# Second attention of a fused block: scores with spread keys, products in the ring banks, dense work between them

**Profiler page.** How to read it: one execution, slowest core, us unless ns; L and a number is a source line. 1 busy time by engine, 2 the same in 40 slices (tenths; PEclk the granted TensorE clock), 3 DMA queues, 4 the chain that set the end, 5 groups by cost and what they waited for, 6 DMA issues and landing times.

```text
span 1964.0 us, 29707 instructions
## 1 busy us (share of the span) xinstructions
PE 1823.4 (93%) x11680; PEld 1493.5 (76%) x11680; DVE 1290.8 (66%) x1954; ACT 860.1 (44%) x1496; POOL 989.6 (50%) x708
## 2 busy tenths in 40 slices
PE   6689999999999999999999999999769888988877
PEld 5568888878888878888887888877657776777766
DVE  4897767677677676777667776776555665465542
ACT  4335434434444443444444444444445554554621
POOL 6446565665666655665565656653123323423330
PEclk9899999999999999999999999999779888988989
DMA  5123232332332323222323223223121121312311
GB/s 175 57 73 91 88 93 77 89 106 88 97 93 83 91 78 113 89 88 85 94 86 103 85 90 97 86 73 102 44 84 55 52 64 61 115 45 65 110 34 43
DMA packets 77321, 164.09 MB, mean 84 GB/s; under 512 B 8832, under 2 KB 9088, under 8 KB 76160
## 3 DMA queue, kind: packets, MB, share of 16 engines
q1 hardware_dynamic: 77184, 162.21, 26.7%
HBM read 153.78 MB, written 8.39 MB: 83 GB/s over the span
## 4 chain that ended last, share of the span: by engine, by line
PE 74%; DVE 14%; ACT 4%; issue 3%; POOL 3%; DMA 1%; POOLq 0%; SPq 0%; ACTq 0%; DVEq 0%
PE ring L414 21%; PE ring L415 20%; PE ring L416 20%; PE att L563 4%; PE att L483 2%; ACT sT L709 2%; PE att L414 2%; PE att L416 2%; PE att L415 1%; DVE sc L1122 1%; POOL w_lo L1362 1%; PE att L550 1%; DVE pT L1124 1%; DVE s_max L1113 1%; DVE sc L1114 1%
## 5 line engine op out<-in xcount | busy, mean ns | idle before, releaser
L1362 POOL TENSOR_TENSOR w_lo<-raw,w_hi 128x512 fp32r<-128x512 f32 (+1 forms) x472 | 698.0, 1492 | 579.3 <-ACT w_hi L709 579.0
L414 PE MATMUL ring<-act_hi,w_hi 128*128 128x512 f32 x1200 | 490.4, 409 | 36.4 <-POOL w_lo L1362 14.7
L415 PE MATMUL ring<-act_hi,w_lo 128*128 128x512 f32 x1200 | 479.6, 400 | 0.0
L416 PE MATMUL ring<-act_lo,w_hi 128*128 128x512 f32 x1200 | 478.3, 399 | 0.0
L709 ACT ACTIVATE w_hi<-raw 128x512 fp32r<-128x512 f32 (+1 forms) x472 | 310.6, 677 | 86.2 <-PE ring L416 42.6
L414 PEld LDWEIGHTS ring<-act_hi,w_hi 128*128 128x128 f32 x1200 | 233.5, 195 | 91.7 <-issue 17.4
L414 PE MATMUL ring<-o_hi,w_hi 128*128 128x512 f32 x704 | 280.1, 398 | 14.9 <-DVE o_lo L1079 9.1
L1362 POOL TENSOR_TENSOR q_lo<-roping,q_hi 128x512 fp32r<-128x512 f32 x128 | 166.2, 1298 | 243.1 <-ACT q_hi L709 243.1
L415 PE MATMUL ring<-o_hi,w_lo 128*128 128x512 f32 x704 | 276.6, 393 | 0.0
L416 PE MATMUL ring<-o_lo,w_hi 128*128 128x512 f32 x704 | 275.8, 392 | 0.0
L416 PEld LDWEIGHTS ring<-act_lo,w_hi 128*128 128x128 f32 x1200 | 232.2, 194 | 51.3
(11 more groups left out here) (120 smaller groups left out, 2652.4 us busy)
## 6 DMA issues: line engine op xcount, KB each, us to landing
raw<-in_stream SPq DMA_DIRECT2D x232, 320.0 KB, 2.9
raw<-in_stream SPq DMA_DIRECT2D x240, 256.0 KB, 2.6
raw<-in_xT SPq DMA_DIRECT2D x16, 256.0 KB, 2.6
y_T<-y_acc SPq DMA_DIRECT2D x4, 1024.0 KB, 4.9
raw<-y_T SPq DMA_DIRECT2D x16, 256.0 KB, 2.9
x<-in_xT SPq DMA_DIRECT2D x16, 256.0 KB, 4.1
out_T<-x SPq DMA_DIRECT2D x4, 1024.0 KB, 4.4
roping<-in_idx SPq DMA_DIRECT2D x1, 768.0 KB, 6.8
```

What stands on the lines that cost most here:

```text
L414: nc.tensor.matmul(out, w[0], x[0], start=start, stop=False)
L415: nc.tensor.matmul(out, w[1], x[0], start=False, stop=False)
L416: return nc.tensor.matmul(out, w[0], x[1], start=False, stop=stop)
L1362: return nc.gpsimd.tensor_tensor(out, whole, f(hi), ALU.subtract)
```

**Timings so far.**

- Time, median of 3 runs: 1967.95 us (1964.6 to 1970.37)
- Profiled execution: 1965.95 us, span 1964.0 us
- TensorE matmuls busy: 1823.4 us (93%), 11680 of them
- VectorE, ScalarE, GpSimd busy: 66%, 44%, 50%
- Chain that ended last, by engine: PE 74%, DVE 14%, ACT 4%, issue 3%, POOL 3%, DMA 1%

**Task.**

```python
def _L0_attn_ref(x, w_q, w_k, w_v, w_o):          # the second attention
    HEADS, D_K = 32, 16
    def proj(w):
        y = jnp.einsum('bsd,ed->bse', x, w)
        return y.reshape(B, S, HEADS, D_K).transpose(0, 2, 1, 3)
    q, k, v = (proj(w_q), proj(w_k), proj(w_v))
    scores = jnp.einsum('bhqd,bhkd->bhqk', q, k) / jnp.sqrt(jnp.float32(D_K))
    attn = jax.nn.softmax(scores, axis=-1)
    out = jnp.einsum('bhqk,bhkd->bhqd', attn, v)
    out = out.transpose(0, 2, 1, 3).reshape(B, S, HIDDEN)
    return jnp.einsum('bse,oe->bso', out, w_o)
...
x = x + _L0_attn_ref(_L0_cond_ref(x, mask, pos, itok, ...), ...)
x = x + _L0_ffn_ref(_L0_cond2_ref(x, itok, ...), ...)
```

**Patch.**

- The keys of the second attention are stored with each sequence's 32 columns at the start of a 128-column block that is otherwise zero (`k2_hi`, `k2_lo`, zeroed once by GpSimd). A window of 128 columns at 96*b puts sequence b's keys at columns 32*b, so that the four sequences add up in one PSUM area without gaps, with 64 columns moved for each matmul (both heads' parities, one sequence) in place of 128. A unit issues 192 score matmuls in place of 96.
- VectorE turns the scores straight from PSUM, in two halves; ScalarE's copies are gone.
- The products of a unit go to the four ring banks, so `att` holds scores alone. `pv` opens all four banks at once, each when its last use was freed.
- TensorE's order in a unit becomes: products of the unit before, all scores, turn of the values, dense work, projections of queries, keys and values of the next unit, dense work. The other engines follow; routed logits leave their bank before the rest of the routing.

```diff
-    o += [("sq", 0), ("sk", 0)]
+    o += [("sq", 0), ("sk", 0), ("sv", 0)]
     for u in range(UNITS):
         c, hb = divmod(u, KC)
-        o += [("sv", u)]
         if u == 0:
-            o += [(n, STEPS - 1) for n in ("ho", "y0", "y1", "y2", "y3")]
+            o += [(n, STEPS - 1) for n in ("ho", "y0", "y1", "y2", "y3")] + [("svT", u)]
             o += [(f"b{j}", CHUNKS - 1) for j in range(KC)]
+        else:
+            o += [(f"pv{b}", u - 1) for b in range(BANKS)] + [("svT", u)]
         if c:
             o += [[("out0", c - 1), ("out1", c - 1)],
                   [("R0", c - 1), ("A0", c - 1), ("L0", c - 1)],
-                  [("G0", c - 1), ("m0", c - 1)],
+                  [("G0", c - 1)],
                   [("R1", c - 1), ("A1", c - 1), ("L1", c - 1)]][hb]
-        o += [("svT", u)]
         if u < UNITS - 1:
-            o += [("sq", u + 1), ("sk", u + 1)]
+            o += [("sq", u + 1), ("sk", u + 1), ("sv", u + 1)]
         if c and hb == 0:
             o += [("out2", c - 1), ("out3", c - 1)]
         if c > 1 and hb == 0:
@@ -83,7 +84,8 @@
         if c > 1 and hb == 1:
             o += [(f"f{j}", c - 2) for j in range(KC)]
         if c and hb == 2:
-            o += [("m1", c - 1), ("m2", c - 1), ("m3", c - 1)]
+            o += [(f"m{j}", c - 1) for j in range(KC)]
+    o += [(f"pv{b}", UNITS - 1) for b in range(BANKS)]
...
-USE, PIECE_OF, PIECES, FINAL = {}, {}, [], []
-for _n, _name in enumerate(ORDER):
-    USE[_name] = _n % BANKS, _n // BANKS
+USE, FREED, LAST, PIECE_OF, PIECES, FINAL = {}, {}, {}, {}, [], []
+_bank, _uses, _frees, _last = 0, [0] * BANKS, [0] * BANKS, [None] * BANKS
+for _name in ORDER:
+    _bank = 0 if _name[0] == "pv0" else _bank
+    _frees[_bank] += _name[0][:2] != "pv"
+    USE[_name], FREED[_name], LAST[_name] = (_bank, _uses[_bank]), _frees[_bank], _last[_bank]
+    _uses[_bank] += 1
+    _last[_bank] = _name
+    _bank = (_bank + 1) % BANKS
...
+            k2_hi, k2_lo = (sb(n, [P, TILES, 4 * P], F32R, second) for n in ("k2_hi", "k2_lo"))
...
-        ring = [ctx.enter_context(nc.psum_tensor(f"ring{b}", [P, CT], F32)) for b in range(BANKS)]
+        banks = ctx.enter_context(nc.psum_tensor("ring", [P, BANKS, CT], F32))
+        ring = [banks[:, b, :] for b in range(BANKS)]
...
+        def spread(k):
+
+
+            return k[:, :, :].rearrange("p a (b x) -> p a b x", b=4)[:, :, :, 0:T]
+
+        def by_sequence(bank):
+            return bank[:, :].rearrange("p (a b t) -> p a b t", a=TILES, b=4)
+
+        def half(x, h):
+
+            return x[:, 2 * h:2 * h + 2, :, :, :].rearrange("p r a q t -> p (r a q) t")
 
...
-                b, n = USE[name]
-                if n:
-                    pe.wait_ge(ring_free[b], n)
+                if LAST[name] is not None:
+                    taken(LAST[name])
                 if name in PIECE_OF:
                     pe.wait_ge(lo_ok, ready(PIECE_OF[name]))
-                return ring[b]
+                return ring[USE[name][0]]
...
-            def scores2(u, q):
+            def scores2(u):
+
 
                 for which in ("sq", "sk"):
                     taken((which, u))
-                if q:
-                    pe.wait_ge(s_evac, soft2(u, 0) * 4 + 4)
-                elif u:
-                    pe.wait_ge(o2_ok, u * 4)
+                if u:
+                    pe.wait_ge(s2_out, u * 2)
                 else:
                     pe.wait_ge(o_ok, STEPS * 4)
                 for t in range(TILES):
-                    for i, (k, x) in enumerate(((k_hi, q2_hi), (k_lo, q2_hi), (k_hi, q2_lo))):
-                        for r in range(GROUP):
-                            ins = nc.tensor.matmul(att[:, r, tile(t)], k[quarter(r), tile(t)], x[quarter(r), q, tile(t)],
-                                                   start=i == 0, stop=i == 2)
-                ins.then_inc(s_full, 1)
+                    for b in range(4):
+                        tokens = slice(t * P + b * T, t * P + b * T + T)
+                        for i, (k, x) in enumerate(((k2_hi, q2_hi), (k2_lo, q2_hi), (k2_hi, q2_lo))):
+                            for r in range(GROUP):
+                                ins = nc.tensor.matmul(att[:, r, t * 2 * T:(t + 1) * 2 * T],
+                                                       k[quarter(r), t, 96 * b:96 * b + P], x[quarter(r), :, tokens],
+                                                       start=b == 0 and i == 0, stop=b == 3 and i == 2)
+                ins.then_inc(s2_full, 1)
 
             def values2(u):
+                out = [opened((f"pv{b}", u)) for b in range(BANKS)]
                 pe.wait_ge(p_ok, soft2(u, 1) + 1)
-                pe.wait_ge(s_evac, soft2(u, 1) * 4 + 4)
                 taken(("svT", u))
                 for t in range(TILES):
-                    heads = slice(t * GROUP, (t + 1) * GROUP)
                     for q in range(2):
-                        for i, (v, p) in enumerate(((v2_hi, p_hi), (v2_lo, p_hi), (v2_hi, p_lo))):
+                        for i, (v, p) in enumerate(((v2_hi, p2_hi), (v2_lo, p2_hi), (v2_hi, p2_lo))):
                             for b in range(4):
-                                ins = nc.tensor.matmul(att[:, b, tile(t)], v[q][quarter(b), t, :],
-                                                       p[q][quarter(b), heads, :],
+                                ins = nc.tensor.matmul(out[b][:, tile(t)], v[q][quarter(b), t, :],
+                                                       p[quarter(b), :, t, q, :],
                                                        start=q == 0 and i == 0, stop=q == 1 and i == 2)
-                ins.then_inc(pv2_full, 1)
+                                if (t, q, i) == (TILES - 1, 1, 2):
+                                    full((f"pv{b}", u), ins)
...
-                values2(u - 1) if u else values(STEPS - 1)
-                proj2("sv", u)
+                if u:
+                    values2(u - 1)
+                scores2(u)
                 if u == 0:
                     for which in ("ho", "y0", "y1", "y2", "y3"):
                         wo(which, STEPS - 1)
-                if c and hb == 0:
-                    out2(0, c - 1)
-                if c and hb == 1:
-                    logits(0, c - 1)
-                if c and hb == 2:
-                    turn_gates(0, c - 1)
-                if c and hb == 3:
-                    logits(1, c - 1)
-                scores2(u, 0)
+                taken(("sv", u))
+                turn(("svT", u), lambda t: v_f[:, tile(t)])
                 if u == 0:
                     lora_o(CHUNKS - 1)
                 if c and hb == 0:
+                    out2(0, c - 1)
                     out2(1, c - 1)
-                if c and hb == 1:
-                    down(0, c - 1)
+                if c and hb in (1, 3):
+                    logits(hb // 2, c - 1)
+                    down(hb // 2, c - 1)
+                    turn_logits(hb // 2, c - 1)
                 if c and hb == 2:
-                    base(0, 0, c - 1)
-                    up(0, 0, c - 1)
-                if c and hb == 3:
-                    down(1, c - 1)
-                scores2(u, 1)
-                if c and hb == 1:
-                    turn_logits(0, c - 1)
-                if c and hb == 3:
-                    turn_logits(1, c - 1)
-                taken(("sv", u))
-                turn(("svT", u), lambda t: v_f[:, tile(t)])
+                    turn_gates(0, c - 1)
                 if u < UNITS - 1:
-                    proj2("sq", u + 1)
-                    proj2("sk", u + 1)
+                    for which in ("sq", "sk", "sv"):
+                        proj2(which, u + 1)
...
             def keys_out(u):
-                copy(k_hi[:, :], full(("sk", u))[:, :]).then_inc(k2_hi_ok, 1)
+                if u == 0:
+                    act.wait_ge(zeroed, 6)
+                copy(spread(k2_hi), by_sequence(full(("sk", u)))).then_inc(k2_hi_ok, 1)
                 refill("sk", u)
 
             def attention_out2(u):
-                act.wait_ge(pv2_full, u + 1)
+                for b in range(BANKS):
+                    full((f"pv{b}", u))
                 for r in range(4):
                     copy(of_pair(o_hi, u % KC, r), by_pair(r)).then_inc(o2_hi_ok, 1)
...
                 if u == 0:
-                    attention_out(STEPS - 1)
+                    for which in ("ho", "y0", "y1", "y2", "y3"):
+                        refill(which, STEPS - 1)
                 else:
                     attention_out2(u - 1)
-                values_f("sv", u)
-                refill("sv", u)
+                turned_values(u)
+                exponent(soft2(u, 0), half(sc2, 0), HD2 ** -0.5)
                 if u == 0:
-                    for which in ("ho", "y0", "y1", "y2", "y3"):
-                        refill(which, STEPS - 1)
                     hidden_o(CHUNKS - 1)
-                if c and hb == 0:
-                    residual_hi(0, c - 1)
-                    refill("out0", c - 1)
```

(161 more changed lines are left out.)

72 lines of the change are left out of this document (25 added, 47 removed).

**Predicted.** No engine alone bounds the second attention; TensorE does most work but stops for ScalarE and VectorE chains. Terms -40 - 10 - 30 + 45 + 5 = -30 us gave 1937 us, range 1893 to 1972.

**Effect.** New time over old: 1.0317, so slower.

| | before | after |
|---|---|---|
| Median | 1966.43 us | 2028.74 us |
| Range of 4 runs | 1964.6 to 1970.37 | 2026.11 to 2033.44 |
| Span and granted clock of the profiled execution | 1964.0 us, 0.952 | 2024.3 us, 0.926 |

The change makes the kernel slower: ratio 1.0317, 95% interval 1.0289 to 1.0344. The forecast was 1937 us, faster.

What follows compares the result with a forecast made beforehand.

Steps and rivals of the forecast that it cites:

- The price of a matmul: Second attention's scores: 96 more matmuls in each of 16 units, 29 ns per instruction whatever its columns, cost 45 us.
- The clock: TensorE in the second attention: a granted clock, 7 to 9 tenths in most slices, falls less often, saving about 30 us.
- The waits: TensorE's stops in the second attention: about 40 of the window's 62 us go, and 10 more in the first units.
- The four banks at once: Opening all four banks at once in the second attention adds perhaps 5 us of waits.
- The other side named: Second attention: TensorE still idles on softmax, clock stays low, doubled matmuls cost nearer twice 45 us; about 1990 us; slower 0.19.

**Why the prediction was wrong.**

**Main cause.** The change doubles the score matmuls of a unit from 96 to 192, a matmul costs the same with 64 columns as with 128, and the new order puts all of them right behind the 96 products, in a block in which TensorE drops to half its clock. Scores took 52.4 us before and 153.0 us after, +100.6 us, while everything else together gained 40 us (waits 29 us, a first score 11 us earlier, products 9 us, against 9 us more of dense work). Of the 100.6 us, 1536 more matmuls at the old 34.1 ns make 52.4 us, and the rise of all 3072 from 34.1 to 49.8 ns makes 48.2 us. On the chip: with the old order and every score matmul split in two, the kernel took 39.3 us more than before; with the new order and half the score matmuls it took 16.7 us less than before.

**The price of a matmul** was read rightly: the forecast took 29 ns for each instruction and none for its columns, 45 us in all, and with every score matmul split in two in the old order the kernel took 39.3 us more (the scores alone 47.6 us more, the waits 20.9 us less). It was mis-sized for the new order, where it applies at half the clock: 54 ns for 2549 of the 3072, 100.6 us instead of 45 us. The Trainium skill, page "TensorEngine Tiling (Array Packing)", section "Instruction Overhead", says that each matmul has an overhead of about 60 cycles, so that one with a single column takes as long as one with 60. The traces go further: four row-packed matmuls took 112 ns together at 2.4 GHz (median), 28 ns each, with 64 and with 128 columns alike, both above those 60. Counted as cycles of TensorE's clock, 60 would be 25 ns at 2.4 GHz and 50 ns at 1.2 GHz, an estimate from that page; 28 and 54 ns were measured.

**The clock is the step that failed.** The forecast credited 30 us for a clock that falls less often, because TensorE would wait less. Instead the granted clock fell from 0.952 to 0.926 over the whole execution, and from 0.86 to 0.80 from the first score on. Some of the credit came (products 70.5 to 61.9 us, dense work and turns 253 to 249 ns a matmul), but the scores lost 48.2 us by their pace. The argument looked only at stops. Before, scores came in sets of 1.49 us between dense projections and nearly always ran at the full clock (all but 163 of 1536 matmuls); products, of which most followed a stop, mostly did not (964 of 1536 at the low level, 5.32 us for 96 of them at a granted clock of 0.50). So the pace of small matmuls behind a stop, 54 to 55 ns, could be read in the trace before. After, products and scores form one block of 288 small matmuls, 8 us long at the full clock and 15.5 us at the low one. Shown: with dense dummy matmuls filling the stop ahead of the block, the products kept the full clock in all but two units, scores fell to 40 ns each, and the kernel was faster than the change (ratio 1.0148 against 1.0317) in spite of 45 us of added work, most of it in time in which TensorE had stood; yet in all eight units with no stop at all the clock still fell inside the scores (granted 0.61 to 0.92). With dense matmuls between the tiles of scores, a score matmul took 37 ns. So a stop ahead is one part, the block of small matmuls itself the other. As an estimate of their shares: 3072 score matmuls at 28 ns would take 86 us; the change took 153.0 us, and with the stops filled 124.3 us. Not shown is which property of these matmuls (32 rows, their weight loads, their number in a row) lets the clock fall, and a kernel with real dense work between products and scores was not run.

**The waits** were to shrink by 50 us and shrank by 29 us (91.6 to 62.2). Two were removed as forecast: ScalarE's copies of scores (22.3 us before) and the routed logits' bank (11.0 us). The wait for the probabilities stayed (42.3 to 36.6 us). One reason is the new order on ScalarE, not seen in the forecast: the second half of the probabilities stands behind the copy of the next unit's values, which waits for TensorE's last projection. Exchanging the two brought the ratio from 1.0317 to 1.0215 and the waits from 62.2 to 47.7 us. A second is VectorE's subtraction for the low part, which now in 25 of 32 cases (before in 11) starts while GpSimd runs a subtraction of its own, and then mostly takes 1.34 us and more in place of 0.68 us. A third, argued from the counts and not tested, is that the later units of the first chunk have only 36 dense matmuls between scores and products, less than the softmax chain takes.

**The four banks at once** were put at 5 us. Stops of about 1 to 1.6 us ahead of the products, most of them ended by the VectorE instruction that frees the last bank, add up to some 9.5 us in eight units.

**The other side named** in the forecast, a clock that stays low so that the doubled matmuls cost nearer twice 45 us, is what happened. Its time of 1990 us does not follow from its own terms: with twice 45 us for the scores, 5 us for the banks, all of the 50 us hoped for in waits and nothing for the clock the sum is +45 us, about 2013 us. A time of 1990 us needs most of the 30 us for the clock as well, which the rival's own condition, a clock that stays low, excludes. The stated range ended at 1972 us, below this rival's own time.

**What to carry to other kernels.**

Count small matmuls, not their columns: packing the output without gaps by issuing twice as many at half the width saved no time on TensorE, and what the rest of the change gained, 16.7 us with half the score matmuls, was less than their price, about 79 us. Price them at the clock of the place where they will stand: read it from rows in which such matmuls stand back to back behind a stop (here 54 to 55 ns each, the products of the kernel before), not from rows between dense work (here 29 ns). When work is reordered on one engine, follow the in-order queues of the others for a copy that now waits in front of the one that matters.

**What was not expected of the hardware.**

- Four row-packed matmuls, 32 rows each, take 112 ns together at a granted clock of 1.00 and 213 ns at 0.50 (medians), with 64 columns as with 128.
- With dense dummy matmuls in place of the stop ahead, the clock fell inside a gapless run of such matmuls: granted 0.61 over 8.62 us of scores in one unit, 0.92 over 5.86 us in the unit before it.
- VectorE's subtraction for the probabilities' low part took 1.21 us on average after the change and 0.81 us before, same shape. The traces show where it comes from: started with GpSimd idle, it took 0.65 to 0.69 us in both; started while GpSimd ran a subtraction, it mostly ended 0.54 to 0.55 us after that one's end, and took up to 1.75 us after the change and 1.78 us before. After the change 25 of 32 started so, before it 11 of 32. No run kept GpSimd away to test it.
